# Second cross attention: a group's front split over two turns

## What was changed

A group's front is now spread over two turns. In the turn of group g the engines do the back of group g, the second half of group g+1's front (transpose of gathered rows, keys, values, spreads), and the first half of group g+2's front (transpose of x, query, scores, best keys, gather). Turns -2 and -1 fill the pipeline. `qT` gets three slots; `memory`, `keyid` and the semaphore of the gather two. The layernorm is cut in two, its moments and its output, of group g+3. The order of the instructions in a turn is new on TensorE, ScalarE and VectorE; GpSimd runs through the groups in one list. The wait of `scores` for tile 0 on the spreads of the group before (`KX_ready`, lines 1374 to 1376) is unchanged, and now stands in another turn. Long runs of removed lines are cut: they are in the kernel above.

```diff
...
 VM = shared("VM", [P, 2, TPG * BPT, H4, HW])
-qT = shared("qT", [P, 2, GT])
+qT = shared("qT", [P, 3, GT])
...
-    def pe_logits(self, pe, g, s, t):
+    def pe_logits(self, pe, g, s, t, slot=None):
         k, out_ = t % 2, bank[3 + t % 2]
+        slot = s if slot is None else slot
         pe.wait_ge(self.logits_used[k], 2 * g + t // 2)
...
-                    mm = nc.tensor.matmul(out_[now, b * P:(b + 1) * P], qT[now, s, at:at + SEQ],
+                    mm = nc.tensor.matmul(out_[now, b * P:(b + 1) * P], qT[now, slot, at:at + SEQ],
                                           KX[now, s, :, at:at + SEQ],
...
-        memory = sb("memory", [P, TPG, D])
+        memory = sb("memory", [P, 2, TPG, D])
         memoryT = sb("memoryT", [P, GT])
         best = sb("best", [P, TPG, 8])
         place = sb("place", [P, TPG, 8], U32)
-        keyid = sb("keyid", [P, TPG], U32)
+        keyid = sb("keyid", [P, 2, TPG], U32)
...
-        gathered = sem("gathered")
+        gathered = [sem(f"gathered{k}") for k in range(2)]
...
-                def scores(g, s, t):
+                def scores(g, t):
...
                     for j in range(BPT):
                         at = t * P + j * SEQ
-                        mm = nc.tensor.matmul(scores_bank[t % 2][j * SEQ:(j + 1) * SEQ, 0:KEYS], qT[:, s, at:at + SEQ],
+                        mm = nc.tensor.matmul(scores_bank[t % 2][j * SEQ:(j + 1) * SEQ, 0:KEYS], qT[:, g % 3, at:at + SEQ],
                                               keysT[:, t, j * KEYS:(j + 1) * KEYS], start=True, stop=True)
                     mm.then_inc(scores_ready[t % 2], 1)
                 def transpose_memory(g):
-                    pe.wait_ge(gathered, 16 * (TPG * g + TPG))
+                    pe.wait_ge(gathered[g % 2], 16 * TPG * (g // 2 + 1))
+                    pe.wait_ge(zT_copied, g + 1)
                     for t in range(TPG):
-                        mm = nc.tensor.transpose(bank[0][:, t * P:(t + 1) * P], memory[:, t, :], C("ident"))
+                        mm = nc.tensor.transpose(bank[0][:, t * P:(t + 1) * P], memory[:, g % 2, t, :], C("ident"))
                     mm.then_inc(memoryT_ready, 1)
-                def keys_values(g):
+                def keys(g):
                     pe.wait_ge(memoryT_copied, g + 1)
                     pe.wait_ge(scores_used[0], 2 * g + 2)
                     nc.tensor.matmul(bank[2][:, :], W("y_wkrepT"), memoryT[:, :], start=True, stop=True
                                      ).then_inc(k_ready, 1)
+                def values(g):
                     pe.wait_ge(scores_used[1], 2 * g + 2)
                     pe_values_of_batches(memoryT, W("y_wvT"), DH).then_inc(v_ready, 1)
-                def front(g):
...
+                def turn(g):
+                    now, next_, later = 0 <= g, 0 <= g + 1 < GROUPS, 0 <= g + 2 < GROUPS
+                    s = g % 2
+                    if now:
+                        att.pe_logits(pe, g, s, 0, g % 3)
+                    if next_:
+                        transpose_memory(g + 1)
+                    if now:
+                        att.pe_logits(pe, g, s, 1, g % 3)
+                    if g > 0:
                         att.pe_OT(pe, g)
-                    if more:
...
+                    if next_:
+                        keys(g + 1)
+                    if later:
+                        pe_zT(pe, g + 2, z_ready, memoryT_copied, zT_ready)
+                    if now:
+                        att.pe_transpose(pe, g, 0)
+                    if next_:
+                        values(g + 1)
+                    if g > 0:
                         att.pe_y(pe, g, W("y_wcT"))
-                    att.pe_transpose(pe, g, 1)
...
+                    if now:
+                        att.pe_logits(pe, g, s, 2, g % 3)
+                        att.pe_transpose(pe, g, 1)
+                    if later:
+                        query(g + 2)
+                    if now:
+                        att.pe_values(pe, g, s, 0)
+                        att.pe_logits(pe, g, s, 3, g % 3)
+                    if later:
+                        scores(g + 2, 0)
+                        scores(g + 2, 1)
+                    if now:
+                        att.pe_transpose(pe, g, 2)
+                        att.pe_values(pe, g, s, 1)
+                    if later:
+                        scores(g + 2, 2)
+                    if now:
+                        att.pe_transpose(pe, g, 3)
+                        att.pe_values(pe, g, s, 2)
+                    if later:
+                        scores(g + 2, 3)
+                    if now:
+                        att.pe_values(pe, g, s, 3)
                 def last(g):
                     att.pe_OT(pe, g)
                     att.pe_y(pe, g, W("y_wcT"))
-                turns(pe, front, turn, last)
+                for g in range(-2, GROUPS):
+                    if g >= 0:
+                        pe.wait_ge(q_copied, g + 1)
+                        pe.wait_ge(KX_ready, KX_DONE * g + KX_DONE)
+                    turn(g)
+                last(GROUPS)
             @block.scalar
             def _(act):
@@ -1451,50 +1463,60 @@
                     act.wait_ge(q_ready, g)
                     nc.scalar.copy(zT[:, :], bank[0][:, :]).then_inc(zT_copied, 1)
-                def copy_q(g, s):
+                def copy_q(g):
                     act.wait_ge(q_ready, g + 1)
-                    att.logits_made(act, g)
-                    nc.scalar.copy(qT[:, s, :], bank[1][:, :]).then_inc(q_copied, 1)
+                    if g >= 3:
+                        act.wait_ge(att.logits_ready[1], 2 * (g - 2))
+                    nc.scalar.copy(qT[:, g % 3, :], bank[1][:, :]).then_inc(q_copied, 1)
                 def copy_memory(g):
                     act.wait_ge(memoryT_ready, g + 1)
                     act.wait_ge(v_ready, g)
                     nc.scalar.copy(memoryT[:, :], bank[0][:, :]).then_inc(memoryT_copied, 1)
-                def spread_k(g, s):
+                def spread_k(g, h):
                     act.wait_ge(k_ready, g + 1)
                     att.logits_made(act, g)
-                    for h in range(H4):
...
+                    act_spread_keys(g % 2, bank[2], h, KX_ready)
+                def turn(g):
+                    now, next_, later = 0 <= g, 0 <= g + 1 < GROUPS, 0 <= g + 2 < GROUPS
+                    if now:
+                        att.act_exp(act, g, 0)
+                    if next_:
+                        copy_memory(g + 1)
+                    if g > 0:
                         att.act_copy_OT(act, g)
-                    att.act_copy_ST(act, g, 0)
...
+                    if now:
+                        att.act_exp(act, g, 1)
+                    if next_:
+                        spread_k(g + 1, 0)
+                    if now:
+                        att.act_copy_ST(act, g, 0)
+                    if later:
+                        copy_zT(g + 2)
+                    if next_:
+                        spread_k(g + 1, 1)
+                    if now:
+                        att.act_exp(act, g, 2)
+                        att.act_copy_ST(act, g, 1)
+                    if later:
+                        copy_q(g + 2)
+                    if next_:
+                        spread_k(g + 1, 2)
+                    if now:
+                        att.act_exp(act, g, 3)
+                    if next_:
+                        spread_k(g + 1, 3)
+                    if now:
+                        att.act_copy_ST(act, g, 2)
+                        att.act_copy_ST(act, g, 3)
+                for g in range(-2, GROUPS):
+                    turn(g)
+                att.act_copy_OT(act, GROUPS)
             @block.vector
             def _(dve):
@@ -1502,11 +1524,14 @@
                 msteps = Steps(dve, match_steps, TPG)
                 bsteps = Steps(dve, att.steps, att.per)
+                def moments_of_x(g):
+                    fsteps.start(g)
+                    layernorm_moments(dve, fsteps, lambda t: x_tile(g, t))
+                    fsteps.end()
                 def normalise_x(g):
-                    fsteps.start(g)
-                    layernorm(dve, fsteps, norm0 + g, lambda t: x_tile(g, t), lambda t: Z[:, t, :],
-                              lambda: dve.wait_ge(zT_ready, g), z_ready)
-                    fsteps.end()
+                    layernorm_output(dve, norm0 + g, lambda t: x_tile(g, t), lambda t: Z[:, t, :],
+                                     lambda: dve.wait_ge(zT_ready, g), z_ready)
                 def find_best(g, t):
                     scores = scores_bank[t % 2][:, 0:KEYS]
@@ -1518,8 +1543,9 @@
                     msteps.did(nc.vector.max_index(out=place[:, t, :], in_max=best[:, t, :], in_values=scores))
                     msteps.settle()
-                    dve.wait_ge(gathered, 16 * TPG * g)
-                    nc.vector.tensor_tensor(keyid[:, t:t + 1], place[:, t, 0:1],
+                    if g >= 2:
```

(102 more changed lines are left out.)

## What the kernel has to compute

```python
# x: (128, 32, 128), kv = ctx_1024: (128, 257, 128), z = layernorm(x)
qp = z @ Wq.T
idx = argmax(qp @ kv^T, -1)                # the best of 257 keys, per token
mem = kv[idx]                              # one gathered row per token
mk, mv = split(mem @ Wkv.T)                # 8 features each, shared by 16 heads
attn = softmax(qh @ mk^T / sqrt(8), -1)    # 16 heads, 32 x 32 in each sequence
x = x + (attn @ mv) @ Wc.T
```

## Baseline

| | before |
|---|---|
| median of 3 runs | 1197.7 us (1188.01 to 1199.3) |
| profiled execution: its own time, its span | 1198.32 us, 1196.5 us |
| TensorE busy over the span | 895.1 us (75%) |
| VectorE, ScalarE, GpSimd busy | 609.8, 425.0, 266.9 us |
| granted TensorE clock, mean | 0.878 |

### Profiler output for the unedited kernel

One profiled execution on the slowest core, in us unless ns is written; L12 is line 12 of the kernel. 1 busy time (PEld: TensorE's weight loads), 2 busy tenths in 40 slices (PEclk: granted clock), 3 DMA queues, 4 the chain that ended last, 5 costly groups with the idle time before them and its releaser, 6 DMA issues. The chain is left out here.

```text
span 1196.5 us, 33285 instructions
## 1 busy us (share of the span) xinstructions
PE 895.1 (75%) x13988; PEld 621.6 (52%) x13988; DVE 609.8 (51%) x2092; ACT 425.0 (36%) x750; POOL 266.9 (22%) x305
## 2 busy tenths in 40 slices
PE   5999677776999999986778785888984886019910
PEld 2555356663777777762445454466663664006610
DVE  3454367765555566533656664566664664400011
ACT  2344244422554454422334333344342332104300
POOL 2113021101011101102321220212112551640055
PEclk9799789996999999996988888899996998559965
DMA  7788511114000000002422320000001000113324
GB/s 247 276 285 314 217 41 46 41 37 141 1 2 1 1 1 2 1 1 83 148 93 82 100 73 20 12 22 14 22 23 54 2 1 0 38 59 100 104 73 85
DMA packets 42210, 85.55 MB, mean 72 GB/s; under 512 B 5448, under 2 KB 22472, under 8 KB 41544
## 3 DMA queue, kind: packets, MB, share of 16 engines
q1 hardware_dynamic: 38352, 75.05, 19.2%
q0 software_dynamic: 3712, 8.40, 2.7%
HBM read 68.22 MB, written 8.39 MB: 64 GB/s over the span
## 5 line engine op out<-in xcount | busy, mean ns | idle before, releaser
L193 POOL TENSOR_SCALAR variance<-moments 128x4 f32<-128x4 f32 x64 | 14.6, 229 | 584.4 <-DVE moments L172 583.7
L1109 PEld LDWEIGHTS bank<-ew,f_hidden 128*128 128x128 f32 x1024 | 124.1, 192 | 29.7 <-issue 29.7
L1109 PE MATMUL bank<-ew,f_hidden 128*128 128x128 f32 x1024 | 124.3, 275 | 0.0
L1167 ACT ACTIVATE f_hidden<-bank,small 128x512 f32<-128x512 f32 x128 | 87.2, 687 | 104.4 <-PE bank L1098 103.8
L1098 PE MATMUL bank<-f_zT,ew 128*128 128x512 f32 x256 | 124.2, 609 | 0.0
L1268 DVE SCALAR_TENSOR_TENSOR X<-bank,f_share,X 128x128 f32<-128x128 f32 x256 | 72.0, 344 | 96.0 <-PE bank L1109 96.0
L318 PE MATMUL bank<-KX,qT 32*32 32x128 f32 x2048 | 72.0, 278 | 1.1 <-issue 1.0
L195 POOL TENSOR_TENSOR rstd<-variance,const 128x4 f32<-128x4 f32 x64 | 66.4, 1038 | 5.4 <-POOL variance L193 0.2
L372 ACT COPY ST<-bank 128x512 f32<-128x512 f32 x64 | 37.3, 583 | 83.3 <-PE bank L363 83.3
L318 PEld LDWEIGHTS bank<-KX,qT 32*32 32x32 f32 x2048 | 57.9, 108 | 12.6 <-issue 9.4
L1098 PEld LDWEIGHTS bank<-f_zT,ew 128*128 128x128 f32 x256 | 44.7, 195 | 33.7 <-issue 32.6
(11 more groups left out here) (216 smaller groups left out, 1758.8 us busy)
## 6 DMA issues: line engine op xcount, KB each, us to landing
keysT<-ctxT_dram SPq DMA_DIRECT2D x64, 514.0 KB, 5.9
c_keysN<-ctxN_dram SPq DMA_DIRECT2D x32, 512.0 KB, 5.1
VX<-V SPq DMA_DIRECT2D x64, 72.0 KB
f_w<-g_w_dram SPq DMA_DIRECT2D x16, 256.0 KB, 3.2
ew<-f_w_dram SPq DMA_DIRECT2D x2, 1024.0 KB, 12.1
QX<-qT SPq DMA_DIRECT2D x32, 64.0 KB, 2.0
rowspace_dram<-zeros SPq DMA_DIRECT2D x1, 2048.0 KB, 9.8
f_places<-rowspace_dram SPq DMA_DIRECT2D x8, 256.0 KB, 3.3
```

The lines of the kernel that those rows point to most:

```text
L1109: mm = nc.tensor.matmul(bank[6 + k][:, t * D:(t + 1) * D], hidden[:, e % 4, f, t * P:(t + 1) * P], ew2[:, at:at + D], start=(f == 0), stop ...
L1167: nc.scalar.activation(hidden[:, e % 4, f, :], bank[2 + 2 * (e % 2) + f][:, :], ACT.Gelu, bias=W("f_b1")[:, 2 * e + f:2 * e + f + 1]).then ...
```

## Measured

The edit cost 2.5% of the run time.

| | before | changed |
|---|---|---|
| median | 1192.9 us (4 runs beside it) | 1219.7 us (4 runs) |
| ratio to before, 95% interval | 1 | 1.0249 [1.0195, 1.0303] |
| profiled execution, span | 1196.5 us | 1224.4 us |
| changed stage, of that span | 207.4 us (536.3 to 743.7) | 244.6 us (529.2 to 773.9) |
| TensorE busy / granted clock in the stage | 151.9 us / 0.86 | 164.0 us / 0.76 |

The kernel is slower by 2.5% (the ratio is not the quotient of the two medians, which is 1.0225 and lies in the same interval). The busy time of VectorE and ScalarE in the stage hardly changes (120.4 and 75.1 us before, 121.1 and 74.7 after), so the new time is waiting, and TensorE running slower.

A forecast was written before the change was run, and what follows sets the result against it. Two waits in sequence were taken to bound each turn: 26.0 against 22.5 us, 21 us over some six turns; plus 7 for filling, less 5 for a lighter turn, gave 20 to 24, taken as 20: 1218 us, between 1197 and 1232.

The forecast's parts named there:

- a loop that every turn must run through: Each full turn's chain through both waits: 26.0 us against 22.5 before, 3.5 us more in some six turns, 21 us.
- First wait: Scores of group g+2 wait for group g+1's last spread, behind group g's last exponential; TensorE stands about 3 us a turn.
- Second wait: Transpose of gathered rows, right after the next turn's first logits, waits for the gather: 4.65 us from the last key's number.
- the matmuls from the transpose to the last logits: TensorE's stretch closing each turn's loop, taken back to back: about 10.7 us of its 18.6 us a turn.
- the filling: At the pipeline's start, a second first half runs without a back: an estimated 7 us more.
- a lighter turn: The turn of the second last group was taken as about 5 us lighter.
- an overlap that might have been missed: In the turn's loop, an unseen overlap would shorten it; so 20 us was taken from 20 to 24.
- The other side: Gather in time, TensorE nearly dense at 20.5 us a turn: about 1188 us; chances: over 1% faster 0.12, within 1% 0.17.

## Looking back

### Why the prediction was right

Forecast was 1218 us, slower; measured were 1219.7 us, 2.5% over the kernel before, and 2.7% on a second occasion. The direction and the mechanism held; two terms inside the sum were mis-sized. That the times agree to 2 us is partly luck: the forecast put 20 us (1.7%) on a kernel before that was taken at 1197.7 us, and with a fourth run that kernel stands at 1192.9, so the measured step is 27 us, and 30 on the second occasion.

- **The main cause.** The new order closes a loop that every turn must run through: last logits, last exponential, last key spread, scores, four searches, gather, transpose of the gathered rows, and the matmuls up to the next last logits. The forecast gave it 3.0 + 7.7 + 4.6 + 10.7 = 26.0 us; in the mean of six turns the same four steps measured 2.87 + 7.95 + 4.67 + 12.05 = 27.5 us, and 26.8 us in a second profile. Before, the turn took 23.2 and 24.2 us in two profiles. The difference of the means is 3.5 us a turn, 21 us in six turns, as forecast (26.0 against 22.5).
- **First wait, the scores behind the last spread:** forecast 3.0 us, measured 2.87 us in each of six turns. With the last two spreads moved ahead of the third exponential it fell to 0.3 us, but from the scores to the last key the chain grew from about 8 to 9 us in five of the turns, since VectorE still had other work to do before its search. The turn fell to 25.1 us and the ratio to 1.0173, an interval that overlaps those of the changed kernel.
- **Second wait, the transpose of gathered rows for the gather:** forecast 4.6 us from the last key's number, measured 3.3 to 6.2 us in six turns, 4.67 in the mean; TensorE stood for 3.1 to 5.7 us of it. Before, this step took 4.4 to 5.4 us in seven turns, but TensorE stood for only 1.1 to 2.4 us of it. With the transpose moved behind the second logits the ratio fell to 1.0132, an interval that just touches the first one of the changed kernel.
- **One behind the other:** both moves together brought 1.0075, clear of the changed kernel's intervals, so 1.7 to 2.0 of the 2.5 to 2.7% were these two waits and what hung on them, the lower clock included (0.84 in the stage, against 0.76 and 0.79). The turn was 23.6 us, about that of before, in a profile that was one of the shorter executions.
- **Mis-sized, the matmuls from the transpose to the last logits:** the sum took them "back to back" at 10.7 us, a share of TensorE's busy time in a stretch of the kernel before whose granted clock was 0.91. They took 12.05 us in the mean and 13.0 us in the turn shown, where the clock was 0.82: for the first 4.5 us behind the wait for the gather it was 0.50, its lower level of 1.2 of 2.4 GHz, and the second logits took 1.93 us there instead of 1.08. With matmuls that nobody reads put into the waits, the same stretch took 10.2 us at a clock of 1.00, and the kernel came to 1.0139 with the scores still behind the spread and the rows no earlier. The turn of before was taken too short as well (22.5 us, from one turn), by about as much as that of after, so that the difference of the turns came out right by luck. The Trainium skill, in "TensorE: Matmul & The Clock Gate" under "HAM oscillation — how this bites in real kernels", describes loops in which DMA waits between bursts of matmuls put the array back to half its clock; the trace agrees, with a granted clock of 0.50 behind a wait of 3.5 us for the gather.
- **Mis-sized, the filling:** forecast was +7 for the extra first half and -5 for a lighter turn, 2 us in sum, and 3 us were taken off again for an overlap that might have been missed. What the stage holds besides six turns grew by 11.5 and 4.9 us in the two pairs of profiles (79.5 against 68.0, 74.9 against 70.0). It grew at the stage's end: from the last transpose of gathered rows on are 36.5 and 33.1 us, against 24.8 and 26.2 before, while the start of the stage up to the first transpose takes 19.7 to 19.9 us in all four. With both waits shortened the kernel is still 0.75% (9 us) slower than before, and this end still takes 32.7 us; that it makes up the rest fits, but was not isolated.
- **The other side** held that the gather lands in time and TensorE's list runs nearly densely, at 20.5 us a turn. It did not come: even with both moves the turn was 23.6 us.

### What to carry to other kernels

Splitting a stage over more turns only buys time if the chain from one turn to the next gets shorter: write that chain down, engine by engine, with durations from the rows, and look where the new order puts a consumer right behind the last step of its producer. Here two such places, both eased by moving a few lines, made up about 1.9% of 2.6%. Before counting a whole wait as won, look at what its consumer's engine still has to do at that moment: here about 1 of 2.5 us came back as VectorE's other work. And price the matmuls behind a recurring wait at the clock that the rows show behind such waits, not at their best.

### What the runs showed of the hardware

- Matmuls whose result nobody reads can pay: five of 512 columns, added to the waits of each turn, brought the granted clock of the stage from 0.76 and 0.79 to 0.90 and the stretch that followed the gather from 12.1 and 12.3 us to 10.2 in the mean. The ratio went from 1.0249 and 1.0270 to 1.0139, whose interval reaches up to 1.0201.
- From the start of the issue of a tile's gather to the transpose that waited for it were 3.2 us in one turn and 5.4 us in the next (650.28 to 653.49 and 678.67 to 684.08); what made the second longer stays open.
- Unchanged stages of the same instructions took 980 to 993 us from one execution to another, so a change of under 1% is better read from its stage and from ratios of many runs than from two spans.
